# Attention kernel: softmax denominators inverted in a column layout through three transfers, the products with them one head later

**Profiler page.** One profiled execution on the slowest core, in us unless ns is written; L12 is line 12 of the kernel. 1 busy time (PEld: TensorE's weight loads), 2 busy tenths in 40 slices (PEclk: granted clock), 3 DMA queues, 4 the chain that ended last, 5 costly groups with the idle time before them and its releaser, 6 DMA issues.

```text
span 585.7 us, 11188 instructions
## 1 busy us (share of the span) xinstructions
PE 551.1 (94%) x4130; PEld 338.9 (58%) x4130; DVE 461.1 (79%) x796; ACT 345.5 (59%) x667; POOL 473.0 (81%) x231
## 2 busy tenths in 40 slices
PE   3988999999999999999999999899999999999996
PEld 3755544566766565466666566456665556555454
DVE  4497797678788898769778888788777788887786
ACT  4415465756666555766666645775666555665772
POOL 3505788979999998989999999889899999989700
PEclk9998998999999999999999999999999999999999
DMA  7440222223332332333313333331223432333002
GB/s 296 99 97 21 56 55 53 47 67 72 73 73 81 84 74 55 72 74 73 70 42 86 95 73 73 73 73 33 56 60 99 120 72 55 78 92 85 19 20 91
DMA packets 23302, 43.74 MB, mean 75 GB/s; under 512 B 5840, under 2 KB 14288, under 8 KB 23248
## 3 DMA queue, kind: packets, MB, share of 16 engines
q1 hardware_dynamic: 23152, 42.76, 29.5%
q10 hardware_dynamic: 96, 0.26, 0.2%
HBM read 4.33 MB, written 2.10 MB: 11 GB/s over the span
## 4 chain that ended last, share of the span: by engine, by line
PE 75%; DVE 15%; ACT 4%; issue 3%; DMA 2%; POOL 0%; SPq 0%; DVEq 0%; ACTq 0%
PE score_q L951 20%; PE acc L977 19%; PE score_t L934 16%; PE misc L1005 11%; DVE max_part L679 7%; DVE rden L699 5%; PE acc L994 4%; ACT probs L622 2%; DVE qk L798 1%; PE acc L1005 1%; DMA probs<-in_w 1%; ACT xn_hi L576 1%; DVE acc L707 1%; PE score_t L1005 1%; PE score_q L934 1%
## 5 line engine op out<-in xcount | busy, mean ns | idle before, releaser
L679 DVE TENSOR_REDUCE max_part<-score_q 128x1 f32<-128x512 f32 x512 | 329.1, 677 | 101.0 <-PE score_q L951 100.3
L622 ACT ACTIVATE probs<-score_t 128x512 f32<-128x512 f32 x496 | 280.1, 598 | 195.8 <-PE score_t L934 190.7
L518 POOL TENSOR_TENSOR psums<-psums,probs 128x1024 f32<-128x1024 f32 x154 | 367.2, 2385 | 20.8 <-ACT probs L622 0.7
L951 PE MATMUL score_q<-k_stack,q_stack 96*128 96x512 f32 x512 | 219.7, 434 | 11.6 <-DVE max_part L679 9.4
L934 PE MATMUL score_t<-q_stack,k_stack 97*128 97x512 f32 x496 | 202.6, 410 | 5.3 <-ACT probs L622 5.2
L951 PEld LDWEIGHTS score_q<-k_stack,q_stack 96*128 96x128 f32 x512 | 96.8, 190 | 88.8 <-issue 36.2
L977 PE MATMUL acc<-probs,v_now 128*32 128x256 f32 x2048 | 138.1, 387 | 0.0
L934 PEld LDWEIGHTS score_t<-q_stack,k_stack 97*128 97x128 f32 x496 | 94.5, 191 | 38.9 <-ACT probs L622 25.6
L518 POOL TENSOR_TENSOR psums<-probs 128x1024 f32<-128x1024 f32 x30 | 71.6, 2386 | 38.7 <-ACT probs L622 36.1
L977 PEld LDWEIGHTS acc<-probs,v_now 128*32 128x32 f32 x2048 | 53.7, 109 | 64.1 <-issue 37.6
L699 DVE RECIPROCAL rden<-acc 128x128 f32<-128x128 f32 x62 | 58.5, 946 | 1.8 <-PE acc L994 1.8
(11 more groups left out here) (134 smaller groups left out, 405.6 us busy)
## 6 DMA issues: line engine op xcount, KB each, us to landing
q_stack<-qk_hi SPq DMA_DIRECT2D x64, 128.0 KB, 2.3
k_stack<-qk_hi SPq DMA_DIRECT2D x62, 128.0 KB, 2.4
attn<-head_out SPq DMA_DIRECT2D x124, 64.0 KB, 2.0
q_stack<-qk SPq DMA_DIRECT2D x32, 128.0 KB, 2.4
k_stack<-qk SPq DMA_DIRECT2D x32, 128.0 KB, 2.4
v_now<-v_next SPq DMA_DIRECT2D x6, 512.0 KB, 3.1
xs<-in_x SPq DMA_DIRECT2D x4, 512.0 KB, 6.0
probs<-in_w SPq DMA_DIRECT2D x4, 512.0 KB, 5.9
```

Of the source, the lines that this page charges most:

```text
L518: nc.gpsimd.tensor_tensor(total, probs[:, 0, :] if a == 1 else total, probs[:, a, :], ALU.add).then_inc(sum_done, 1)
L622: nc.scalar.activation(probs[:, c, HALF * u:HALF * u + HALF], score_bank(i, h, c, u)[:, :], ACT.Exp, scale=SCALE).then_inc(exp_done, 1)
L679: nc.vector.tensor_reduce(max_part[:, h % 2, k:k + 1], score_q[(UNITS * h + k) % MAXBANKS][:, :], AX_X, ALU.max, negate=True).then_inc(max ...
L951: nc.tensor.matmul(score_q[g % MAXBANKS][:, :], q_stack[0:PARTS, slot, P * c:P * c + P], k_stack[0:PARTS, slot, HALF * u:HALF * u + HALF], ...
```

**Old kernel.**

- time, median of 3 runs: 590.22 us (589.75 to 590.71)
- profiled execution: 587.47 us, its span 585.7 us
- TensorE (PE) busy: 551.1 us, 94%
- GpSimd (POOL) busy: 473.0 us, 81%
- VectorE (DVE) busy: 461.1 us, 79%
- ScalarE (ACT) busy: 345.5 us, 59%
- granted TensorE clock, mean: 0.99

**Computes.**

```python
q = q.reshape(b, NUM_HEADS, D_K, l)      # D_K = 32, l = 1024
attn = jnp.einsum('bhct,bhcs->bhts', q, k) * SCALE
attn = jax.nn.softmax(attn, axis=-1)
out = jnp.einsum('bhts,bhcs->bhct', attn, v)
out = _conv1x1(out.reshape(b, c, h, w), Wp, bp)
...
x = x + _L0_conv_ref(_gn(x), ...)
x = x + _L1_conv_ref(_gn(x), ...)
```

**Modification.** For 26 of the 32 heads ("far": not head 7 of any iteration, and not heads 5 and 6 of the last) ScalarE copies the denominators from `acc` to `den_rows`. One transfer takes one partition of each quarter, 4 x 256 values, into `den_cols`, eight elements in each of 128 partitions; VectorE inverts these; a second transfer writes them to a tensor in device memory, a third reads them back to all 32 partitions of each quarter in `rden`. The product, the high and the low part of such a head come a head later, at (1, 1), (2, 0) and (2, 1), and its `regroup` too. The other six heads keep the old way. In SyncE's order the first two transfers stand ahead of `take_values`, the third behind it.

```diff
+DEN_COPY_AT, INVERT_COLUMNS_AT = (4, 0), (5, 1)
+FAR_NORMALIZE_AT, FAR_HIGH_OUT_AT, FAR_LOW_OUT_AT = (1, 1), (2, 0), (2, 1)
+DEN_COLS = 1024 // 128
...
+def far(i, h):
+
+    return h != HEADS - 1 and not (i == ITERS - 1 and h >= HEADS - 3)
+
+
+def head_back(i, h, back):
+
+    n = HEADS * i + h - back
+    return (n // HEADS, n % HEADS) if n >= 0 else None
...
+            def denominators_to_columns(i, h):
+
+                n = fars_before(i, h)
+                sp.wait_ge(den_copied, n + 1)
+                wait(sp, cols_done, n)
+                sp.dma_start(den_cols[:, :], den_rows[0:P:D, :].rearrange("j (p e) -> j p e", e=DEN_COLS)).then_inc(den_in, 16)
+
+            def inverse_to_rows(i, h):
+
+                n = fars_before(i, h)
+                sp.wait_ge(cols_done, n + 1)
+                wait(sp, rden_in, 16 * n)
+                sp.dma_start(inverse.rearrange("(p e) -> p e", e=DEN_COLS), inverse_cols[:, :]).then_inc(inverse_out, 16)
+
+            def inverse_back(i, h):
+
+                n = fars_before(i, h)
+                sp.wait_ge(inverse_out, 16 * (n + 1))
+                wait(sp, product_done, HEADS * i + h)
+                sp.dma_start(rden[:, :], inverse.rearrange("(j o t) -> j o t", j=QUARTERS, o=1).broadcast_to((QUARTERS, D, TQ))
+                             ).then_inc(rden_in, 16)
...
+                    done = head_back(i, h, 2)
+                    if done and far(*done):
+                        regroup(*done)
+                    done = head_back(i, h, 1)
+                    if done and far(*done):
+                        denominators_to_columns(*done)
+                        inverse_to_rows(*done)
+                    elif done:
+                        regroup(*done)
                     if h == HEADS - 1 and not last:
                         take_values(i, 0)
-                    if h == 0:
-                        if not first:
-                            regroup(i - 1, HEADS - 1)
-                    elif h == 2:
-
-                        regroup(i, 0)
-                        regroup(i, 1)
-                    elif h > 2:
-                        regroup(i, h - 1)
+                    if done and far(*done):
+                        inverse_back(*done)
...
+            def copy_denominators(i, h):
+
+                n = fars_before(i, h)
+                act.wait_ge(den_mm, HEADS * i + h + 1)
+                wait(act, den_in, 16 * n)
+                nc.scalar.copy(den_rows[:, :], acc[h % 2][:, TQ:2 * TQ]).then_inc(den_copied, 1)
...
-                            if (c, u) == HIGH_OUT_AT and (h > 0 or not first):
-                                head_out_high(*((i, h - 1) if h > 0 else (i - 1, HEADS - 1)))
+                            done = head_back(i, h, 2)
+                            if (c, u) == FAR_HIGH_OUT_AT and done and far(*done):
+                                head_out_high(*done)
+                            done = head_back(i, h, 1)
+                            if (c, u) == DEN_COPY_AT and done and far(*done):
+                                copy_denominators(*done)
+                            if (c, u) == HIGH_OUT_AT and done and not far(*done):
+                                head_out_high(*done)
...
+            def invert_columns(i, h):
+                n = fars_before(i, h)
+                dve.wait_ge(den_in, 16 * (n + 1))
+                wait(dve, inverse_out, 16 * n)
+                nc.vector.reciprocal(inverse_cols[:, :], den_cols[:, :]).then_inc(cols_done, 1)
...
-                dve.wait_ge(rden_done, 2 * (n + 1))
+                if far(i, h):
+                    dve.wait_ge(rden_in, 16 * (fars_before(i, h) + 1))
+                else:
+                    dve.wait_ge(rden_done, 2 * (nears_before(i, h) + 1))
...
-                            if h > 0 or not first:
-                                done = (i, h - 1) if h > 0 else (i - 1, HEADS - 1)
+                            done = head_back(i, h, 2)
+                            if done and far(*done):
+                                if (c, u) == FAR_NORMALIZE_AT:
+                                    product(*done)
+                                if (c, u) == FAR_LOW_OUT_AT:
+                                    head_out_low(*done)
+                            done = head_back(i, h, 1)
+                            if done and far(*done):
+                                if (c, u) == INVERT_COLUMNS_AT:
+                                    invert_columns(*done)
+                            elif done:
                                 inverts = [(3, 0), (3, 0)] if no_maxima(i, h) else INVERT_AT
```

More of the change, by code:

```diff
@@ L179, in attention_blocks @@
         rden = sb("rden", [P, TQ])
+        den_rows = sb("den_rows", [P, TQ])
+        den_cols = sb("den_cols", [P, DEN_COLS])
+        inverse_cols = sb("inverse_cols", [P, DEN_COLS])
+        inverse = nc.dram_tensor("inverse_denominators", (T,), F32, kind="Internal").ap()
         head_out = sb("head_out", [P, 2, 2, TQ], F32R)
@@ L247, in attention_blocks @@
         rden_done = sem("rden_done")
+        den_copied = sem("den_copied")
+        den_in = sem("den_in")
+        cols_done = sem("cols_done")
+        inverse_out = sem("inverse_out")
+        rden_in = sem("rden_in")
         head_done = sem("head_done")
@@ L259, in wait, with fars_before, nears_before @@
                 eng.wait_ge(s, value)
+        def fars_before(i, h):
+            return sum(far(a, b) for a in range(ITERS) for b in range(HEADS) if HEADS * a + b < HEADS * i + h)
+        def nears_before(i, h):
+            return HEADS * i + h - fars_before(i, h)
         def head_rows(h):
```

**Outcome.** Faster: a run takes 0.72% less time than it did.

| | before | changed |
|---|---|---|
| time, median of 7 runs each | 590.22 us (588.48 to 592.87) | 585.33 us (584.65 to 588.82) |
| profiled execution, its span | 587.47 us, 585.7 us | 584.98 us, 582.8 us |
| VectorE busy | 461.1 us | 426.5 us |
| ScalarE busy | 345.5 us | 350.6 us |

The ratio is 0.9928, with a 95% interval of 0.9902 to 0.9953: 4.9 us less by the medians. VectorE is busy 34.6 us less and the time falls by a seventh of that.

What follows compares the result with a forecast made beforehand. TensorE was taken to set the pace, waiting on VectorE for score banks; near 8 us regained less 3 to 4 us of new waits left a gain of 4 to 5, so 585.5 us, range 578.5 to 592.

Steps and rivals of the forecast that it cites:

- 49 us of VectorE are worth about 8: Dropping 52 of 62 wide reciprocals saves VectorE 49 us; only bank waits return, 26/31 of 9.4 us, near 8 us.
- GpSimd forbids much more: GpSimd's seven additions take 16.7 us in each of an iteration's last four heads, which last about 17, limiting the gain.
- The three transfers fit: Three attn-like transfers in series, some 8 us with issue, about fit between chunk 4 and the next head's chunk 1 product.
- ScalarE's 26 copies lie mostly in idle time: ScalarE gains 26 copies of a form that took 0.37 us, 10 us in all, mostly in its idle time.
- The late low part holds TensorE by some tenths in heads with no projection in chunk 2: Chunk 3's values product waits for the low part, now after (2, 1)'s reduction: some tenths of a us in those heads.
- 3 to 4 us of new waits: All waits the change adds, put together at 3 to 4 us and set against the 8 us gained.

**Why the time came out as predicted, and what the sum had wrong.**

I had forecast 585.5 us (578.5 to 592); the kernel took 585.33 us against 590.22. The main cause of the gain is that VectorE no longer holds back the release of TensorE's score banks: with nothing but the wide reciprocals of 26 heads shrunk in place the kernel took 579.96 us where the kernel before took 588.35, and TensorE's waits for a bank fell from 9.4 us to 3.4. Of these 8.4 us the change keeps 4.9. That the forecast came out to 0.2 us is in part luck: the total of the price was right, and what made it up was not. "By the heads" below means the distances between ScalarE's copies of the transposed maxima, one in each head, in one profiled execution of each kernel, from head 1 of the first iteration to head 6 of the last. They are 485.1 us before (483.7 with a stretch of lower clock taken out) and 481.5 changed.

- **49 us of VectorE are worth about 8.** I had taken 26/31 of the 9.4 us of bank waits. Near: 8.4 us by the medians, but the bank waits fell by 6.0 only, and by the heads the shrinking in place was worth 5.7 us, or 7.2 with the stretch of lower clock, of which more below. Where the other 41 us went can be seen from the heads: from head 4 to head 7 of an iteration all kernels took 18.34, 16.46 and 16.42 us, with wide reciprocals or without. TensorE's work for projections fills these heads, and the reciprocals were free there.
- **GpSimd forbids much more.** I had taken this as a ceiling that the gain stays under, and put nothing for GpSimd in the sum. It took some of the gain. I had priced seven additions at 16.7 us from their durations; start to start they take 17.73 us, longer than heads 5 and 6 with 16.4, and GpSimd falls behind until TensorE waits for its sums in chunk 3 of head 0: 0.4 us in one wait before, 2.9 us in three after. The head from 0 to 1 grew from 16.31 to 16.83 us, and with one addition of each head cut short it took 16.04 and 15.75. Over its three occurrences GpSimd costs the kernel before 1.1 us and the changed one 3.5, so it hides 2.4 us of the gain. With GpSimd so relieved in both, the change gained 4.6 us by the heads and by the medians, and the shrinking of the reciprocals in place 7.3. I had first taken GpSimd for the whole story, from additions without a gap in both traces; the runs refuted that, since the relief of GpSimd alone gave 2.1 us and that of VectorE alone 8.4.
- **The three transfers fit.** Right. With the copy put back and all transfers left out every head was as long as in the change to 0.03 us. VectorE idled 5.6 us in 7 heads for the first transfer and 2.0 us in two for the third, off the path.
- **ScalarE's 26 copies lie mostly in idle time.** This is the step that failed, and the largest price of the change: with the products late but neither copies nor transfers the kernel took 581.09 us, with the copies put back 584.85, which is 3.8 us by the medians. By the heads it is 2.7 us, and by the fastest run of each 2.6; three of the eight runs with the copies had a lower mean clock than any without. The idle time was real, 1.9 us in a head, but lay ahead of the exponential after which the copy is put. From there to chunk 5 ScalarE's exponentials are what frees TensorE's banks, and in ten heads with no projection in chunk 4, a copy of 0.37 us made the head about 0.28 us longer.
- **The late low part holds TensorE by some tenths in heads with no projection in chunk 2.** Right in kind, too large in size, and in fewer heads. TensorE waited for the low part in head 2 of the two middle iterations alone, 0.35 us each; the other heads with no projection in chunk 2 did not wait. What I had not seen is ScalarE's high part, which at its new place delays an exponential in head 3 and makes TensorE wait 0.73 us for a bank in place of 0.45. The late product without copy and transfers took 581.09 us, ratio 0.9866, against 0.9863 for the old place: nothing by the times, 0.8 us net by the heads, as the late product also saves 0.28 us in each head from 7 to 0. I had given the low part most of the 3 to 4 us of new waits. That total was right (3.8 us, from the ratios 0.9863 and 0.9928, and 3.5 by the heads), its parts were not: the copy took what I had given to the low part.

What stays open is the clock. By the heads, with the stretch of lower clock taken out of the kernel before, the change gains 2.2 us and the shrinking of the reciprocals in place 5.7; the medians give 4.9 and 8.4. That stretch cost 1.5 us, and the mean granted clock of that execution was 0.990. None of the 30 runs of the kernel before made beside the experiments was above 0.990, down to 0.981, while five of the six with the reciprocals shrunk stood at 0.993 (the sixth, 0.987, took 583.85 us), the changed kernel reached 0.993, and the kernel before with GpSimd's additions cut short, whose profiled execution lacks the stretch, 0.992. That such a stretch comes with the kernel before in every run, and is a part of what the change removes, is likely by these clocks and not shown. Counted in, the heads give 3.7 and 7.2 us, and 1.2 us are left in both. Whether fewer waits of TensorE early in the loop keep its clock up was not tried.

**What to carry to other kernels.**

An engine's relief is worth what the waits for it were worth, not its busy time; take the sum from the waits and check it by shrinking the work in place, before building the machinery that makes the small work right. Idle time of a helping engine counts only at the place in its order where the new work goes: look at what it does next, and who waits for that. Compare runs at the same granted clock before a difference of medians is split into causes: here the medians hid that GpSimd took 2.4 us of the gain. A table of the length of every repeated stage, from one marker instruction, told here in one look what totals of waits had hidden, a quarter of a microsecond at a time.

**What the runs showed of the hardware.**

- A reciprocal over 128x8 elements took 203 ns and one over 128x128 took 948 ns, 6.2 ns for each further element of a partition, where a maximum over 512 elements took 683 ns, 1.3 ns each. The first read another memory than the second, so the slope is rough. The Trainium skill (VectorE: DVE Perf Modes, section First, the fixed hardware budget) says that a reciprocal is an iterative divide with a repeat count of eight on the first two slices of the pipe; 6.2 ns an element against 1.3 for the maximum agrees with it.
- Writing 4 KB in rows of 32 bytes to device memory landed in 1.5 us, and reading 1 KB rows back kept VectorE waiting twice in 26, 2.0 us together, and no head longer; packets under 512 bytes rose from 5840 to 13120 in the execution, with no head longer for it either. The Trainium skill (DMA: Bandwidth & Descriptors, section Why small descriptors are slow (HBM only)) puts a penalty on small pieces to device memory, none between on-chip buffers; at these sizes no run here shows it.
- GpSimd's additions of 2.385 us follow one another at 2.53 us, and the trace gives most of them as running without a gap, though each waits for the one before by a semaphore. The durations understate the pace by 6%.
- Where the clock was full, the same head took the same time to 0.03 us in every kernel in which nothing on its path was changed. A quarter of a microsecond a head can be read from one trace, though it is under the spread of the times.
